# A recurrent recommender kernel: Tanh gates in the softmax bodies, one fetch moved a body earlier, less zeroing, loop registers made in the sixth step, idle products

## The diff under test

- Softmax bodies: in steps 3 and 4 the r and z gates are computed as 0.5 tanh(x/2) + 0.5 (a Tanh, a semaphore wait, a Copy). A one-column Exp call after step 2 loads the table, the Exp itself stays after step 3, and the Sigmoid call that loads the table back moves behind step 4. Masks move from step 1 to step 0, `normalise` from step 3 to step 4.
- In SOFT_4 TensorE runs 2 and 5 idle products in steps 3 and 4; before the first body 14 and 10 instead of 12.
- The first fetch of the fourth group moves from SOFT_2 to the body before it.
- Zeroing: ScalarE zeroes 16 ring slots instead of 18 and smaller later pieces, and takes over `mult` and `score` from VectorE; GpSimd zeroes only `sparse`; 16 DMAs of half a slot each copy those zeros into ring slots 16 to 23 once the first rows are filed, and the first filing of the second group waits for them.
- Registers: TensorE's slot is made in step 5 and carried over in a register, its other counts follow behind step 0's products; ScalarE's move to step 1; VectorE's (`flip`, counts) are made in step 5 and carried over, and its wait for `mult` moves behind step 0's first two operations.

```diff
@@ sync
-            sp.wait_ge(s_zero, 3)
+            sp.wait_ge(s_zero, 2)
...
+            sp.wait_ge(s_nought, 1)
+            sp.wait_ge(s_filed["x1"], 2)
+            for k in range(16 * 2, 24 * 2):
+                sp.dma_start(ringf[:, k * RB // 2:(k + 1) * RB // 2],
+                             sparse[:, :, :].rearrange("p k d -> p (k d)")).then_inc(s_zero_late, 16)
+            sp.wait_ge(s_zero_late, 256)
@@ gpsimd
-            nc.gpsimd.memset(ringf[:, 18 * RB:(RING - 8) * RB], 0.0).then_inc(s_zero, 1)
+            nc.gpsimd.memset(sparse[:, :, :], 0.0).then_inc(s_nought, 1)
@@ sequence
                 sets = phase.first + phase.second
+                if phase is MIX_2_LAST:
+                    sets += ("x4",)
+                elif phase is SOFT_2:
+                    sets = ("x3",)
@@ tensor
-            for _ in range(12):
-                mm(bank_1[:, 0:P], ident[:, :], ident[:, :], start=True, stop=True)
+            def keep_busy(n):
+                for _ in range(n):
+                    mm(bank_1[:, 0:P], ident[:, :], ident[:, :], start=True, stop=True)
+            keep_busy(14)
             plan = Plan(pe)
             e = plan.e
+            keep_busy(10)
@@ tensor, one
-                here, then = slot_of(pe, "here", body), slot_of(pe, "then", body + 1)
...
                         if width:
                             att_layer1(p, width, m)
+                        if u == 0:
+                            here = 0 if phase is ALONE_FIRST else slot.copy()
+                            if "x3" in sets or phase in (MIX_2, MIX_2_LAST):
+                                n0 = -1 if phase is ALONE_LAST else since(pe, plan, phase, body, 0)
+                            if "x4" in sets:
+                                n1 = since(pe, plan, phase, body, 1)
+                            filed_before(phase, body, n0, n1)
...
+                        if u == 5:
+                            then = slot_of(pe, "then", body + 1)
+                            slot.set(then)
+                    if u in (3, 4) and phase is SOFT_4:
+                        keep_busy(3 * u - 7)
@@ scalar
-            zero(RING - 8, 8)
+            fill(ringf[:, (RING - 8) * RB:(RING - 8) * RB + 2 * (IDX + MISC)], 0.0)
+            fill(ringf[:, spare[0]:RING * RB], 0.0)
+            fill(mult[:, :, :].rearrange("p k d -> p (k d)"), 1.0)
+            fill(score[:, :, :].rearrange("p k d -> p (k d)"), 0.0)
...
+                        if first:
+                            act.wait_ge(s_zero_late, 256)
...
-                load_gate_functions()
+            def gate(to, phase, src, lo, g, by_tanh):
+                for mode, at, width in phase.parts:
+                    x = src[:, lo + at:lo + at + width]
+                    if by_tanh:
+                        c = 4 * mode + g
+                        last = A(to[:, at:at + width], x, ACT.Tanh, bias=half_col[:, c:c + 1], scale=0.5)
+                    else:
+                        last = A(to[:, at:at + width], x, ACT.Sigmoid, bias=bias(mode, g))
+                if by_tanh:
+                    halves[0] += 1
+                    last.then_inc(s_half, 1)
+                    act.wait_ge(s_half, halves[0])
+                    last = A(to[:, 0:phase.width], to[:, 0:phase.width], ACT.Copy, bias=0.5, scale=0.5)
+                return last
...
+                    by_tanh = phase.soft >= 0 and u in (3, 4)
+                    gate(r_t, phase, bank_r, lo, R_, by_tanh).then_inc(r_ok, 1)
...
+                    if u == 2 and phase.soft >= 0:
+                        A(table_call[:, :], iota_p[:, :], ACT.Exp, scale=0.0)
                     if u == 3 and phase.soft >= 0:
                         exps(phase.soft)
+                    if u == 4 and phase.soft >= 0:
+                        load_gate_functions()
@@ vector, one
-                    flip = held(dve, "flip", (body & 1) * (UN * P), 0, UN * P)
-                    k = attended[phase] - 1
-                    begun = dve.snap((since(dve, plan, phase, body, 0) - 1) * UN)
-                    dve.wait_ge(s_bc[k], since(dve, plan, phase, body, k) * (16 * (k + 1)))
+                    flip_now, begun, landed_now = flip.copy(), shares.copy(), landed.copy()
...
                     last.then_inc(pre_ok, 1)
+                    if u == 0 and phase.aug:
+                        dve.wait_ge(s_bc[attended[phase] - 1], landed_now)
...
-                    if u == 3 and phase.soft >= 0:
+                    if u == 4 and phase.soft >= 0:
                         normalise(phase.soft)
...
+                    if u == 5 and (phase.aug or phase is SOFT_1):
+                        k = attended.get(phase, 0) - (1 if phase.soft < 0 else 0)
+                        flip.set(((body + 1) & 1) * (UN * P))
+                        shares.set(larger(dve, "gone", body - e[0], 0, 0, 4 * BODIES) * UN)
+                        landed.set(since(dve, plan, None, body + 1, k) * (16 * (k + 1)))
```

More of the change, by code:

```diff
@@ L140, in build_dien @@
         bias_col = sb("bias_col", [P, 12])
+        half_col = sb("half_col", [P, 12])
         aw1 = sb("aw1", [P, 4, P])
@@ L217, in build_dien @@
         s_zero_late = sem("s_zero_late")
+        s_nought = sem("s_nought")
         s_stage = [sem(f"s_stage{f}") for f in range(8)]
@@ L242, in build_dien @@
         s_exp = sem("s_exp")
+        s_half = sem("s_half")
         s_prob = sem("s_prob")
@@ L393, in _ @@
                 sp.dma_start(att_dram[g, T:ROWS, :].rearrange("(a b) d -> a (b d)", a=P),
-                             ringf[:, RB * 20:RB * 20 + past]).then_inc(s_ztail, 16)
+                             ringf[:, RB * 8:RB * 8 + past]).then_inc(s_ztail, 16)
             sp.wait_ge(s_ztail, 16 * NG)
@@ L546, in sequence @@
                     if key == "x4":
[L547 to L550, removed]
+                        if phase is MIX_2_LAST:
+                            n, unit = 0, larger(pool, "none", body - e[1], 0, 0, 1)
+                        else:
+                            n = since(pool, plan, phase, body, 1)
+                            unit = n * 2
                         out += [(6 + k, 3, unit + k, n + 1, "x4", n) for k in (0, 1)]
@@ L722, in _ @@
             copied = {MIX_2: 1, MIX_2_LAST: 1, MIX_3: 2, SOFT_3: 2, MIX_4: 3}
+            slot = Kept(pe, "slot", 0, (RING - 1) * RB)
             def one(phase, body, nxt=None):
@@ L736, in one @@
                     w = phase.width
-                    if u == 0:
-                        filed_before(phase, body, n0, n1)
                     if u == 5 and phase.soft >= 0:
@@ L757, in one @@
                         att_layer3(phase.att_before, body + 1)
-                    tick, at = (u // 2 * 2 + 2, here) if u < UN - 2 else (0, then)
-                    into = phase if u < UN - 2 else nxt
-                    x_of = lambda width: ticks(at, tick, 2, width)
                     if u % 2 == 0:
@@ L768, in one @@
                             att_layer1(p, width, m)
+                        if u == 0:
[5 more added lines that the diff above has]
+                            filed_before(phase, body, n0, n1)
+                        tick, into = (u // 2 * 2 + 2, phase) if u < UN - 2 else (0, nxt)
+                        at = here if u < UN - 2 else then
+                        x_of = lambda width: ticks(at, tick, 2, width)
                         if u == UN - 2:
@@ L833, in load_gate_functions, with fill @@
                 A(table_call[:, :], iota_p[:, :], ACT.Sigmoid)
-            def zero(first, n):
-                none = iota_p[:, 0:1].to_broadcast([P, n * RB])
-                return A(ringf[:, first * RB:(first + n) * RB], none, ACT.Copy, scale=0.0)
+            def fill(to, value):
+                any_ = iota_p[0:to.shape[0], 0:1].to_broadcast(list(to.shape))
+                return A(to, any_, ACT.Copy, bias=value, scale=0.0)
             act.wait_ge(s_consts, 2)
             load_gate_functions()
-            zero(0, 9).then_inc(s_zero, 1)
-            zero(9, 9).then_inc(s_zero, 1)
+            fill(ringf[:, 0:8 * RB], 0.0).then_inc(s_zero, 1)
+            fill(ringf[:, 8 * RB:16 * RB], 0.0).then_inc(s_zero, 1)
             act.wait_ge(s_permt, 1)
@@ L849, in _ @@
             A(feat[2][D:D + ND, :], bank_2[0:ND, 0:B], ACT.Copy).then_inc(s_feat, 1)
-            act.wait_ge(s_table, NG)
-            act.wait_ge(s_misc, 1)
-            zero(RING - 8, 8)
+            act.wait_ge(s_perm, 1)
+            fill(ringf[:, (RING - 8) * RB:(RING - 8) * RB + 2 * (IDX + MISC)], 0.0)
+            fill(ringf[:, spare[0]:RING * RB], 0.0)
+            fill(mult[:, :, :].rearrange("p k d -> p (k d)"), 1.0)
+            fill(score[:, :, :].rearrange("p k d -> p (k d)"), 0.0)
             plan = Plan(act)
@@ L926, in exps @@
                   accum_out=ssum[:, :]).then_inc(s_exp, 1)
-                load_gate_functions()
+            halves = [0]
+            def gate(to, phase, src, lo, g, by_tanh):
[4 more added lines that the diff above has]
```

(45 more changed lines are left out.)

## The program it belongs to

```python
def step(h, inp):                       # GRU, over T = 200 steps
    r = sigmoid(i_r + h_r); z = sigmoid(i_z + h_z)
    n = tanh(i_n + r * h_n)
    h = where(v, (1.0 - z) * n + z * h, h)
...
s = mlp(concat([q, keys, q - keys, q * keys]))       # 256 -> 64 -> 16 -> 1
att = softmax(where(t < length, s, -1e9))
...
def step(h, inp):                       # AUGRU
    z = av * sigmoid(i_z + h_z)
    h = where(v, (1.0 - z) * h + z * n, h)
...
x = batchnorm(concat([sparse_emb, dense_feature, h_last]))
return relu(relu(x @ w1 + b1) @ w2 + b2) @ out_w + out_b
```

## The kernel as it stood

| | before |
|---|---|
| median of 3 executions | 1081.17 us (1079.91 to 1084.33) |
| the profiled execution, its span | 1086.5 us, 1084.8 us |
| PE / DVE / ACT / POOL busy | 968.0 / 752.3 / 536.1 / 549.8 us |
| chain that ended last | PE 62%, DVE 17%, issue 7%, ACT 6%, POOL 3%, DMA 2% |
| mean granted clock of TensorE | 0.954 of 2.4 GHz |
| PE busy in 100 to 200 us (one-group phase) | 97.42 of 100 us |
| PE busy, clock in 800 to 840 us (last softmax) | 34.53 of 40 us, 0.87 |
| PE busy, clock in 950 to 1060 us (AUGRU alone) | 86.99 of 110 us, 1.00 |
| PE clock in 27 to 55 us (first body) | 0.50 |

### One profiled run, no edit

The page is one execution under the profiler, slowest core; times in us unless marked ns, Lnnn a source line. Parts: engine busy times, 40 slices in busy tenths (PEclk is TensorE's granted clock), DMA queues, the critical chain, the costliest instruction groups (busy, mean ns, idle before and its releaser), DMA issues.

```text
span 1084.8 us, 24292 instructions
## 1 busy us (share of the span) xinstructions
PE 968.0 (89%) x6041; PEld 825.7 (76%) x6041; DVE 752.3 (69%) x2915; ACT 536.1 (49%) x1687; POOL 549.8 (51%) x684
## 2 busy tenths in 40 slices
PE   4699999999999999989999998999798877878776
PEld 2698888888888888878888877887687655656554
DVE  7557676676766766768888876887655566666665
ACT  7345555555555555555555544554444334444442
POOL 5777777777767777666777474774610000000000
PEclk9579999999999999999999998999987899999998
DMA  4111111111111111111111111212341110010010
GB/s 128 18 23 27 31 26 26 31 27 26 31 29 27 27 28 29 26 24 35 31 32 30 30 29 35 38 32 41 28 25 25 24 39 19 19 39 19 19 39 0
DMA packets 103326, 32.84 MB, mean 30 GB/s; under 512 B 92979, under 2 KB 102644, under 8 KB 103284
## 3 DMA queue, kind: packets, MB, share of 16 engines
q1 hardware_dynamic: 86004, 23.49, 10.4%
q0 software_dynamic: 17280, 8.88, 6.6%
HBM read 21.10 MB, written 0.73 MB: 20 GB/s over the span
## 4 chain that ended last, share of the span: by engine, by line
PE 62%; DVE 17%; issue 7%; ACT 6%; POOL 3%; DMA 2%; DVEq 1%; POOLq 0%; SPq 0%; ACTq 0%
PE bank_r L644 22%; PE bank_n L644 6%; PE bank_z L644 5%; PE bank L664 5%; PE bank_r L638 5%; DVE m_t L1164 5%; ACT r_t L944 4%; PE bank L657 4%; PE bank L658 4%; PE bank_z L638 4%; DVE keep_t L1181 3%; PE bank_n L638 3%; DVE az_t L1177 3%; DVE bank_n L1170 3%; POOL fetched L491 3%
## 5 line engine op out<-in xcount | busy, mean ns | idle before, releaser
L491 POOL DMA_INDIRECT fetched<-emb,stage_idx x520 | 496.4, 955 | 154.2 <-issue 139.2
L944 ACT ACTIVATE r_t<-bank_r,bias_col 128x64 f32<-128x64 f32 (+1 forms) x432 | 144.7, 339 | 345.6 <-PE bank_r L644 345.4
L1164 DVE SCALAR_TENSOR_TENSOR m_t<-bank_n,bias_col,r_t 128x64 f32<-128x64 f32 (+1 forms) x432 | 134.3, 314 | 222.1 <-ACT r_t L944 185.2
L644 PE MATMUL bank_r<-keep_t,minus_r 128*128 128x64 f32 (+1 forms) x864 | 184.3, 300 | 78.7 <-DVE keep_t L1181 76.6
L644 PEld LDWEIGHTS bank_r<-keep_t,minus_r 128*128 128x128 f32 x864 | 135.2, 197 | 149.8 <-DVE keep_t L1181 141.9
L644 PE MATMUL bank_n<-state,gw 128*128 128x64 f32 (+1 forms) x864 | 187.9, 304 | 0.0
L949 ACT ACTIVATE z_t<-bank_z,bias_col 128x64 f32<-128x64 f32 (+1 forms) x432 | 144.8, 339 | 75.1 <-PE bank_z L644 65.0
L644 PE MATMUL bank_r<-v_t,gw 128*128 128x64 f32 (+1 forms) x864 | 178.5, 293 | 1.4 <-DVE v_t L1194 0.2
L644 PE MATMUL bank_z<-state,gw 128*128 128x64 f32 (+1 forms) x864 | 169.7, 282 | 0.0
L1170 DVE SCALAR_TENSOR_TENSOR bank_n<-m_t,bias_col,bank_n 128x64 f32<-128x64 f32 (+1 forms) x432 | 136.7, 320 | 14.9
L957 ACT ACTIVATE n_t<-bank_n 128x128 f32<-128x128 f32 (+1 forms) x416 | 104.8, 252 | 84.4 <-DVE bank_n L1170 81.0
(11 more groups left out here) (156 smaller groups left out, 1085.9 us busy)
## 6 DMA issues: line engine op xcount, KB each, us to landing
ring<-state SPq DMA_DIRECT2D x160, 64.0 KB
mult<-att_dram SPq DMA_DIRECT2D x72, 128.0 KB, 3.1
fetched<-emb,stage_idx POOLq DMA_INDIRECT x520, 2.3
gw<-gate_w SPq DMA_DIRECT2D x1, 768.0 KB, 5.2
aw<-att_w SPq DMA_DIRECT2D x2, 256.0 KB, 3.6
att_dram<-ring SPq DMA_DIRECT2D x4, 128.0 KB
ring<-ints SPq DMA_DIRECT2D x1, 411.0 KB, 3.7
gw<-gate_w SPq DMA_DIRECT2D x2, 192.0 KB, 5.3
```

Source lines behind the costliest of these rows:

```text
L491: return nc.gpsimd.indirect_dma_start(out=dst, out_offset=None, in_=emb[:, :], in_offset=bass.IndirectOffsetOnAxis(ap=idx, axis=0))
L644: last = mm(to[:, lo:lo + width], w_of(mode), h[:, at:at + width], start=False, stop=True, skip_group_check=True)
L944: last = A(r_t[:, at:at + width], bank_r[:, lo + at:lo + at + width], ACT.Sigmoid, bias=bias(mode, R_))
L1164: last = v.scalar_tensor_tensor(m_t[:, at:at + width], bank_n[q][:, hn + at:hn + at + width], bias(mode, HN_), r_t[:, at:at + width], ALU. ...
```

## A guess before measuring

TensorE was taken to bound the early phases, the step's chain (TensorE, r, VectorE, state) the late ones. Softmax bodies 15 us net, registers 7 and fetch 2 sum to 24, so 1057 us, range 1043 to 1073 (8 chances in 10).

## Measured

The kernel now needs 3.6% less time.

The changed kernel took 1041.58 us (median of 4 executions, 1039.54 to 1045.55), where before took 1080.91 (4 executions): a ratio of 0.9635, 95% interval 0.9603 to 0.9667. The forecast was 1057, with 1043 to 1073 as its range; the kernel gained 39.3 us where 24 were forecast.

The account below looks back on a forecast made before the run.

Parts of the forecast that it names:

- Idle time and slow clock: Softmax bodies: 2.5 us of TensorE idle in each of four, 10 in all, plus some 12 us of slow clock saved.
- the step of 5.12 us before: Last softmax: read as slowed by the lower clock after idle time, with 5.82, where steps had been 3.46 us apart.
- The cost of Tanh, Copy and the loads: Softmax bodies: Tanh plus Copy and loads that don't fit give back 1.7 us a body, 7 in all.
- The start: Kernel start: zeroing leaves VectorE, DMAs compete with gathers, idle products may help; no net change, within 5 us either way.
- The 4 MB of late zeroing by DMA: Start: 16 large DMAs share engines with gathers; holding up the first body is part of the 1092 us case (slower: 0.05).
- The registers: Body starts: TensorE issues nothing for 0.40 us; moving register work saves 0.15 us a body over about 50, 7 us.
- The fetch: Second softmax: the fourth group's first fetch stalls it by 2.30 us, of which 2 us are saved.

## Looking back

### Why the kernel gained more than was forecast

The main cause of the gain is the softmax bodies, where TensorE no longer idles through two table loads and no longer falls to its lower clock: with their old order put back alone the kernel took 1058.4 us instead of 1041.6. The forecast had this cause and the direction right. It came out at 1057 us, 15 too high, because it took the start at nothing, took back too much for the new gates, and priced the registers too low.

- **Idle time and slow clock, forecast at 10 and 12 us: about right.** Putting the old order back costs 18.9 us in the bodies concerned. The steps with the loads make about 8.8 of them, 2.4 in each of the first three softmaxes and 1.5 in the last; about 1.0 is a wait for `mult` behind the third. The slow steps come to about 9.4: 5.7 in the last softmax, where 12 and 5 idle products under the old order kept the clock up and the body took 29.07 us instead of 34.75; and 0.9 to 1.6 in each of the others, where the granted clock is 0.5 in the slow step. In the first of these, a second run with the same instructions kept its clock and took 24.16 us instead of 25.67. One reading was off: the step of 5.12 us before, counted among the slow ones, holds the wait for the loads, and the clock was still up in most of it (0.87 and more until 830 us).
- **The cost of Tanh, Copy and the loads, forecast at 7 us: this step failed.** It had every added operation lengthen the chain. Against the run with the old order, the steps that grew add up to 1.3 us over all four softmax bodies. In the first softmax the step with Tanh gates and the Exp but no load takes 2.8 us, where that body's steps without either take 2.4 to 2.9; the z gate's two operations end while VectorE still joins r and n. So the softmax bodies gave 18.9 us net where 15 were forecast.
- **The idle products got no term, and they were needed.** The forecast had the clock stay up by the new order alone. Without the 7 products in the last softmax it fell, that body took 32.32 us instead of 27.57, and the kernel 1047.4. In that body, then, the clock's share of the gain hangs on these products.
- **The start, forecast at no net change: this step failed most.** It looked at ScalarE's zeroing, the DMAs and the idle products, and missed that VectorE's first operation took 4.93 us instead of 0.29. GpSimd's zeroing of 5.21 us held it, and the sort, the index table and every gather stand behind it. With that zeroing put back alone the operation took 5.43 us, the first step came 5.15 us later and the kernel took 1045.4 us. The 4 MB of late zeroing by DMA, feared as a rival, held up nothing that shows: TensorE waited 3.76 us for the first body's rows, 3.72 before. Between the two traces the first n came 3.6 us earlier and the first two bodies were 3.9 shorter, 7.5 in all. Part of that goes with the clock: in the stretch from 55 to 75 us the granted clock was 0.67 before and 1.00 after. Whether the idle products at the start did this was not tried.
- **The registers, forecast at 0.15 us a body and 7 us: priced too low.** Put back alone they cost 10.3 us: 0.14 us a body in the first half of the one-group phase and little in the rest of it, but 0.5 in the ordinary bodies of the two-group phases and 0.35 in the last. In the last phase that is more than the 0.25 by which before and after differ, so the gain itself is somewhat smaller.
- **The fetch, forecast at 2 us: right in kind.** With only the softmax order put back, the second softmax body took 27.69 us where before took 31.47, and the step from its second to its third n 3.0 where it took 4.9. The 2.0 us are the stall; the rest of the difference includes slow clock in before, but this part was not undone by itself. A stall of the same kind in the third softmax, 2.32 us, is still there.

Taken together, 7.5 us at the start, 3.9 in the softmax bodies and 3.3 for the registers make 14.7 of the 15.4 us that the forecast missed. This is a rough sum, since the first two are read from traces and the third from times.

Left open: before, VectorE waited 2.94 us for `mult` behind the third softmax. With the register work and the wait's place put back it did not wait there, and with the softmax order put back 1.0 us, so neither alone explains it.

The single parts put back cost 16.8, 10.3 and 3.9 us, 31.0 together. Measured by their ratios to the kernel before, run beside each, they cost 19.9, 13.1 and 7.6, 40.6 together, as much as the whole gain. So what the fetch, the `mult` wait and overlaps between the parts add lies between nothing and 8 us, and these runs do not narrow it.

### What to carry to other kernels

When an engine's gap is priced, look at the clock of the steps behind it too: in the last softmax here the slow steps cost 5.7 us and the loads themselves 1.5, and 7 idle products of 0.25 us held the slow steps off. Added operations are priced by what they end later, not by their length. And read the first rows of a start: one operation that takes 17 times its usual duration beside another engine's long memset may hold everything behind it, here for some 4 to 5 us.

### Hardware behaviour that was not expected

- A GpSimd memset of 6,144 elements a partition (5.21 us) held up a VectorE `tensor_scalar` on 256 int32 elements until it ended: 4.93 and 5.43 us with it, 0.29 without. The Trainium skill ("SBUF — State Buffer", "SBUF: two separate sides") says that VectorE operations in a two-port mode and GpSimd operations take a shared port pair as an exclusive lock, held for a whole instruction. The trace agrees as far as the times go: the operation ended 0.14 us behind the memset. In which mode it ran, no run here shows.
- In the last softmax TensorE's clock fell behind idle times of 1.23 and 1.37 us in one step, after earlier gaps or idle products in the steps before. In the case of 1.23 us, 5 products in that step kept it up.
- Idle time alone did not decide it. Behind the same idle time of 2.46 us the granted clock fell to 1.2 GHz in one run and stayed at 2.4 GHz in another, and in the third softmax after it stayed at 2.4 GHz behind a wait of 2.32 us.
- Nor did work alone bring it back at once: at the start of the trace of before, TensorE was busy 13.0 of 13 us from 55 to 68 us at a granted clock of 0.50, and the clock rose at about 68 us.
- With the 16 zeroing DMAs of 256 KB in flight, 353 GB/s over 10 us, the gathers of the first body came no later: TensorE waited 3.76 us for them, 3.72 without.
